# Subtracting the maximum in an attention kernel: the matmul that starts three score banks gives way to copies of the maxima by VectorE and ScalarE

## The chip, the core and the metric

The kernel runs on one core of a Trainium2 chip. The metric is the device time of one execution in microseconds (us); before the change it is 1791.03 us, the median of 3 runs (1790.49 to 1791.81).

## What is computed

One transformer block: self-attention, cross-attention and a gated feed-forward part, each behind a layer norm and with a residual sum, for 8 batches of 256 rows of width 128. The context has 1601 rows of width 96 for each batch; there are 16 heads of width 64. Cut to the step that matters:

```
h = _layernorm(x, g2, b2)
q = (h @ wq2);  k = (cond @ wk2);  v = (cond @ wv2)        # 16 heads of 64
attn = jnp.einsum('bqhd,bkhd->bhqk', q, k) * scale
attn = jax.nn.softmax(attn, axis=-1)
out = jnp.einsum('bhqk,bkhd->bqhd', attn, v) @ wo2 + bo2
x = out + x
```

## The kernel before, in words

**Pairs and tiles.** The cross-attention (stage CROSS) takes about three quarters of the time. Its work is 64 pairs, numbered g = 0 to 63: 8 batches, and 8 pairs of heads (`hp` 0 to 7) in each. A pair has 512 columns (2 heads of 256 queries) and goes through the context in CT = 13 tiles of 128 rows. For each tile, TensorE makes the scores in one of three PSUM banks (`s_ps`, NSB = 3), ScalarE makes the exponential twice (`p_32`, and rounded, `p_hi`, lines 880 and 881), VectorE makes the low part `p_lo = p_32 - p_hi` (line 1172), and TensorE multiplies the values by `p_hi` twice and by `p_lo` once (lines 1640 to 1643, and for the last tile 1630 and 1634) into one bank that all 13 tiles add to.

**Score banks.** Tiles 0, 1 and 2 of a pair start a bank each; each later tile adds to the bank of the tile three before it, because the kernel keeps differences of keys (`x_stat`, line 1614, four matmuls of 256 columns). The softmax needs the column's maximum subtracted. This is done once for each bank, at tiles 0, 1 and 2: a matmul of 512 columns (line 1609) multiplies a matrix `ones0`, which is 1 in one row, by `ct_hi`, whose row 96 holds minus the maximum, and so writes that row to all 128 partitions of the bank. It starts the accumulation (`start=True`).

**Where the maxima come from.** Two pairs ahead, TensorE makes 16 groups of scores (line 1578, banks `mx_ps`, two in turn) and VectorE reduces each (`mxp`, line 1153), then all of them (`negm`, line 1163). Group n+2 is written to the bank of group n, so its matmul waits until VectorE has read group n. In step t of a pair (t = 0 to 12) come these groups: step 9 has 10 and 11, step 10 has 12, step 11 has 13, step 12 has 14 and 15. At the start of the next pair SyncE's queue issues four transfers (line 528) that lay `negm` out as the row of `ct_hi`.

**The order of the work.** Every engine runs a list in program order, with semaphores between them. In step t, TensorE makes the scores of tile t+3, then the maxima, then the values of tile t; ScalarE the exponentials of tile t+2 and then its copies; VectorE the low part of tile t+1 and then the maxima. The scores of tiles 0, 1 and 2 of the next pair are so made in steps 10, 11 and 12 of the present one. In four of the steps, TensorE, ScalarE and SyncE also make and move keys for the next pair (`kap`: lines 1367, 796 and 536); the scores of the next pair's tile 0 wait for the first of these transfers, `kap_in[0]`. At a batch boundary (hp 7) SyncE also issues the 8 larger transfers of the next batch's key differences (line 546) and three short ones (lines 506 to 508). In pairs with hp 3, VectorE also copies the next batch's transposed context (line 983, in steps 5, 7, 9 and 11). In pairs with hp 4 to 6, GpSimd makes differences (lines 673 to 688).

Of the kernel before, what the change touches and what calls it, by code (L numbers as in the profile page):

```python
# [34 lines left out]
F32 = mybir.dt.float32  # L35
# [81 lines left out]
def build(nc, x, ctx, w, out):  # L117
# [15 lines left out]
    with ExitStack() as stack:  # L133
# [6 lines left out]
        def sem(name):  # L140
            return stack.enter_context(nc.semaphore(name))
# [56 lines left out]
        def flat(t):  # L198
# [7 lines left out]
        dk_hi = flat(raw[:, 1:3]).bitcast(F32R)  # L206
        dk_lo = flat(w1[:])

        CT_A = 11
        ct32 = wt.rearrange("p a c d -> p (a c d)")[0:DC, SKP:SKP + CT_A * P]  # L210
        ct32_end = sb("ct32_end", [DC, (CT - CT_A) * P])
# [32 lines left out]
            sem(n) for n in ("wr_ready", "wr_done", "wk_done", "diff_done", "d_ready", "dhi_done", "dlo_done",  # L244
                             "kap_ready", "kap_done", "qr_ready", "qr_done"))
        c32_done, c32_diff = sem("c32_done"), sem("c32_diff")
        kap_in = [sem(f"kap_in{n}") for n in range(2)]
        d_in = [sem(f"d_in{n}") for n in range(4)]
        end_in = sem("end_in")
# [37 lines left out]
        def tile_ahead(st, pr, t, n, last):  # L287

            nxt = pr.next((t + n) // st.nt, last)
            return (nxt, (t + n) % st.nt) if nxt else None  # L290
# [133 lines left out]
        def dcols(n):  # L424

            return slice(DGROUPS[n][0] * P, (DGROUPS[n][-1] + 1) * P)
# [83 lines left out]
        def mrows(sp, st):  # L510
# [19 lines left out]
            def kap_rows(pr, n, parts=range(4)):  # L530
# [4 lines left out]
                for i in parts:  # L535
                    sp.dma_start(x_stat[i][DC:P, KAP_IN[n]].bitcast(F32),
                                 kap[QROWS * i:QROWS * i + QROWS, KAP_IN[n]].bitcast(F32)).then_inc(kap_in[n], 16)

            def d_rows(b, n, parts=(x_old, x_new)):

                sp.wait_ge(dhi_done, 4 * b + n + 1)
                if b > 0:
                    sp.wait_ge(s["scores_ready"], (b * NP_ - 1) * CT + DGROUPS[n][-1] + 1)
                src = dk_hi[0:DC, dcols(n)].bitcast(F32).rearrange("p (o c) -> p o c", o=1).to_broadcast([DC, 2, dwidth(n)])
                for dst in parts:
                    sp.dma_start(dst[0:DC, :, dcols(n)].bitcast(F32), src).then_inc(d_in[n], 16)

            def body(pr, last):
# [7 lines left out]
                if st is CROSS:  # L556
                    after = pr.next(1, last)
                    new = pr.hp == NP_ - 1 and not last
                    if after and pr.g > 0:
                        row(after)  # L560
                    if new:
                        load_end(sp, pr.b + 1, (pr.bs + 1) % 2)
                        d_rows(pr.b + 1, 0)
                        d_rows(pr.b + 1, 1)
                    if after:
                        kap_rows(after, 0)
                    if after and pr.g == 0:
                        row(after)
                    if new:
                        d_rows(pr.b + 1, 2)  # L570
                    k = st.slot(pr.hp, CT - 1)
                    sp.wait_ge(s["exp_done"], (pr.g + 1) * CT)
                    sp.dma_start(p_lo[sh.CLAST:sh.CLAST + LEFT, k, :].bitcast(F32),
                                 p_hi[TWICE:sh.CLAST, k, :].bitcast(F32)).then_inc(s["prow_in"], 16)
                    if new:
                        d_rows(pr.b + 1, 3)
                    if after:
                        kap_rows(after, 1)
                    return
# [214 lines left out]
        def _(act):  # L794
# [20 lines left out]
            def d_high(n, b, bank):  # L815
# [3 lines left out]
                act.wait_ge(d_ready, b * 4 + n + 1)  # L819
                copy(dk_hi[0:DC, dcols(n)], bank[0:DC, 0:dwidth(n)]).then_inc(dhi_done, 1)  # L820

            def kap_copy(pr, n, bank):

                act.wait_ge(kap_ready, 4 * pr.g + n + 1)
                copy(kap[:, dcols(n)], bank[:, 0:dwidth(n)]).then_inc(kap_done, 1)
# [40 lines left out]
            def attention(st):  # L866
# [17 lines left out]
                def body(pr, last):  # L884
                    steps, nxt = plan(st, pr, last)
                    for t in range(st.nt):
# [2 lines left out]
                        ahead = tile_ahead(st, pr, t, LEAD_ACT, last)  # L889
                        if ahead:  # L890
                            exponentials(*ahead)
                        for what, arg in steps[t]:
                            if what == "z":
                                z_parts(st, pr.b + 1, (pr.bs + 1) % 2, z_bank[st])
# [76 lines left out]
        def _(dve):  # L971
            v = nc.vector

            def d_low(n, b, bank):

                dve.wait_ge(dhi_done, b * 4 + n + 1)
                v.tensor_tensor(out=dk_lo[0:DC, dcols(n)], in0=bank[0:DC, 0:dwidth(n)],
                                in1=dk_hi[0:DC, dcols(n)].bitcast(F32), op=ALU.subtract).then_inc(dlo_done, 1)

            def context_copy(n, b, bank):  # L980

# [183 lines left out]
            def attention(st):  # L1165
# [9 lines left out]
                def body(pr, last):  # L1175
                    steps, nxt = plan(st, pr, last)
                    for t in range(st.nt):
                        ahead = tile_ahead(st, pr, t, LEAD_DVE, last)
                        if ahead:
                            low_part(*ahead)  # L1180
                        for what, arg in steps[t]:
# [139 lines left out]
        def _(pe):  # L1321
# [260 lines left out]
            def attention(st):  # L1582
                s = S[st.name]

                def scores(pr, t):
# [17 lines left out]
                    if pr.hp == 0:  # L1603
                        for n in range(4):
                            if t == DGROUPS[n][0]:
                                pe.wait_ge(d_in[n], 16 * D_DMAS * (pr.b + 1))
                    if t < NSB:

                        mm(dst[:], ones0[:], ct_hi[:, kp, m_row(pr)], start=True, stop=False)  # L1609

                    for part, q in enumerate((q_hi, q_lo)):
                        for hh in range(PAIR):
                            h = slice(hh * SQ, hh * SQ + SQ)
                            ins = mm(dst[:, h], x_stat[2 * hh + part][:, c], q[:, k, h], start=False, stop=(part, hh) == (1, 1),  # L1614
                                     skip_group_check=t >= NSB)
                    ins.then_inc(s["scores_ready"], 1)

                def values(pr, t):
# [229 lines left out]
```

## Time and profile before

| what | value |
|---|---|
| median of 3 runs | 1791.03 us (1790.49 to 1791.81) |
| the profiled execution, its time | 1791.98 us |
| its span (first to last instruction) | 1789.8 us |
| granted TensorE clock, mean | 1.0 |
| TensorE matmuls, busy | 1768.4 us (99%) |
| VectorE busy | 1453.7 us (81%) |
| ScalarE busy | 1448.2 us (81%) |
| GpSimd busy | 441.0 us (25%) |
| DMA moved | 90.16 MB, mean 50 GB/s |

Busy time is the time in which an engine executes, as the profile sees it; matmuls are pipelined, so each row's duration is longer than the distance to the next one, and it is the distance of starts that tells what a matmul costs. The same holds for VectorE and ScalarE, where an instruction begins some hundredths of a us before the end of the one ahead. The idle time shown in brackets ends with the instruction of its row, and the arrow names what released it. The cross stage lies between about 361 and 1747 us of the span.

### The profile page before, as it was taken

What the parts mean: (1) busy time and instruction counts of PE and PEld (TensorE: products, weight loads), DVE (VectorE), ACT (ScalarE), POOL (GpSimd) and SP (SyncE); (2) the same over time, 40 slices, a digit from 0 to 9 for tenths busy, and PEclk for the clock granted to TensorE, in tenths of its full rate; (3) what the DMA queues carried; (4) which work ended last, traced back from release to release, by engine and by line L of the source; (5) the groups of instructions that cost most, each with busy time, mean ns of one, the idle gap of its engine ahead of it and who ended that gap; (6) DMA issues with size and microseconds to landing.
All of it is one profiled execution on the core that took longest, in us unless ns stands there. A gap on an engine that the chain in (4) does not pass through costs nothing.

```text
span 1789.8 us, 32265 instructions
## 1 busy us (share of the span) xinstructions
PE 1768.4 (99%) x10746; PEld 1532.0 (86%) x10746; DVE 1453.7 (81%) x2907; ACT 1448.2 (81%) x3164; POOL 441.0 (25%) x487
## 2 busy tenths in 40 slices
PE   8999999999999999999999999999999999999999
PEld 7888888878888888888888888888888888888877
DVE  6777777778888888888888888888888888888864
ACT  4778888868888887888888888888888888888883
POOL 1343333312230241024102421241223022301001
PEclk9999999999999999999999999999999999999999
DMA  5000010221123213212421141114111411131110
GB/s 131 1 2 2 9 34 2 39 52 40 39 70 86 45 40 86 66 41 47 100 52 40 39 112 40 39 42 120 40 40 43 116 40 40 40 98 39 40 39 24
DMA packets 137250, 90.16 MB, mean 50 GB/s; under 512 B 100160, under 2 KB 113344, under 8 KB 137088
## 3 DMA queue, kind: packets, MB, share of 16 engines
q1 hardware_dynamic: 136672, 87.98, 22.1%
q8 instruction: 88, 1.44, 0.3%
q14 instruction: 74, 0.61, 0.1%
q10 hardware_dynamic: 416, 0.13, 0.0%
HBM read 11.08 MB, written 1.05 MB: 7 GB/s over the span
## 4 chain that ended last, share of the span: by engine, by line
PE 92%; DMA 2%; SPq 2%; DVE 1%; ACT 1%; issue 1%; POOL 0%; ACTq 0%; DVEq 0%; POOLq 0%
PE bank L1614 21%; PE bank L1640 11%; PE bank L1643 11%; PE bank L1641 11%; PE bank L1578 10%; PE bank L1534 6%; PE bank L1609 3%; PE bank L1367 3%; PE bank L1574 2%; PE bank L1555 2%; PE bank L1557 2%; PE bank L1556 2%; PE bank L1595 2%; DMA x_new<-wt 2%; PE bank L1596 1%; PE bank L1597 1%
## 5 line engine op out<-in xcount | busy, mean ns | idle before, releaser
L1172 DVE TENSOR_TENSOR p_lo<-p,p_hi 128x512 fp32r<-128x512 f32 (+1 forms) x960 | 688.6, 718 | 11.1 <-ACT p_hi L881 10.3
L1153 DVE TENSOR_REDUCE mxp<-bank 128x1 f32<-128x400 f32 (+1 forms) x1024 | 560.6, 569 | 143.1 <-PE bank L1578 132.1
L880 ACT ACTIVATE p<-bank 128x512 f32<-128x512 f32 x960 | 587.9, 612 | 16.9 <-PE bank L1614 14.3
L881 ACT ACTIVATE p_hi<-bank 128x512 fp32r<-128x512 f32 x960 | 596.3, 621 | 0.0
L1578 PE MATMUL bank<-ct_hi,q_hi 96*128 96x400 f32 (+1 forms) x1024 | 320.0, 353 | 2.7 <-DVE mxp L1153 2.6
L745 POOL TENSOR_TENSOR o_sum<-o_sb,o_sum 128x256 f32<-128x256 f32 x112 | 89.3, 798 | 942.2 <-ACT o_sb L847 942.2
L1640 PE MATMUL bank<-p_hi,cn_hi 128*97 128x512 f32 x768 | 312.1, 406 | 0.4 <-ACT u_sb L796 0.4
L1643 PE MATMUL bank<-p_lo,cn_hi 128*97 128x512 f32 x768 | 302.8, 394 | 0.2 <-DVE p_lo L1172 0.2
L1641 PE MATMUL bank<-p_hi,cn_lo 128*97 128x512 f32 x768 | 301.7, 393 | 0.0
L1614 PE MATMUL bank<-q_lo,a_both 128*128 128x256 f32 x832 | 234.0, 281 | 0.0
L1614 PE MATMUL bank<-q_hi,x_new 128*128 128x256 f32 x832 | 233.8, 281 | 0.0
L1614 PE MATMUL bank<-q_hi,a_both 128*128 128x256 f32 x832 | 233.5, 281 | 0.0
L1614 PE MATMUL bank<-q_lo,x_new 128*128 128x256 f32 x832 | 233.4, 281 | 0.0
L1614 PEld LDWEIGHTS bank<-q_hi,a_both 128*128 128x128 f32 x832 | 156.8, 188 | 51.5
L1614 PEld LDWEIGHTS bank<-q_hi,x_new 128*128 128x128 f32 x832 | 157.0, 189 | 36.7
L1578 PEld LDWEIGHTS bank<-ct_hi,q_hi 96*128 96x128 f32 x1024 | 176.7, 189 | 7.4 <-DVE mxp L1153 5.3
L796 ACT ACTIVATE wt<-bank 128x512 fp32r<-128x512 f32 (+3 forms) x259 | 134.8, 520 | 55.5 <-PE bank L1367 45.9
L1643 PEld LDWEIGHTS bank<-p_lo,cn_hi 128*97 128x97 f32 x768 | 124.5, 162 | 53.7 <-DVE p_lo L1172 0.9
L847 ACT ACTIVATE o_sb<-bank,rden 128x128 f32<-128x128 f32 x512 | 145.8, 371 | 28.1 <-DVE rden L1094 22.6
L1614 PEld LDWEIGHTS bank<-q_lo,x_new 128*128 128x128 f32 x832 | 156.5, 188 | 0.0
L1614 PEld LDWEIGHTS bank<-q_lo,a_both 128*128 128x128 f32 x832 | 156.5, 188 | 0.0
L1137 DVE TENSOR_TENSOR q_lo<-bank,q_hi 128x512 fp32r<-128x512 f32 (+1 forms) x128 | 88.2, 689 | 83.9 <-ACT q_hi L796 83.7
(153 smaller groups left out, 2830.2 us busy)
## 6 DMA issues: line engine op xcount, KB each, us to landing
x_new<-wt SPq DMA_DIRECT2D x128, 112.0 KB, 2.2
a_both<-wt SPq DMA_DIRECT2D x128, 112.0 KB, 2.2
x_new<-wt SPq DMA_DIRECT2D x128, 96.0 KB, 2.1
a_both<-wt SPq DMA_DIRECT2D x128, 96.0 KB, 2.1
x_new<-raw SPq DMA_DIRECT2D x16, 384.0 KB, 5.2
a_both<-raw SPq DMA_DIRECT2D x16, 384.0 KB, 4.5
craw<-in_ctx SPq DMA_DIRECT2D x8, 576.0 KB
q_hi<-negm SPq DMA_DIRECT2D x256, 0.5 KB, 2.0
```

Source lines behind the costliest of these rows:

```text
L796: return nc.scalar.activation(dst, src, ACT.Copy)
L847: i = nc.scalar.activation(o_sb[:, hh, j, :], bank[:, j * (D + 2):j * (D + 2) + D], ACT.Copy, scale=rden[:, QT * hh + j:QT * hh + j + 1])
L880: nc.scalar.activation(p_32[0:kr, k, :], s_ps[bank][0:kr, :], ACT.Exp, scale=SCALE)
L881: nc.scalar.activation(p_hi[0:kr, k, :], s_ps[bank][0:kr, :], ACT.Exp, scale=SCALE).then_inc(s["exp_done"], 1)
L1153: v.tensor_reduce(mxp[:, k, n // 4, n % 4:n % 4 + 1], mx[n % len(mx)][:, 0:MXW[n % 4]], AX.X, ALU.max).then_inc(s["mx_read"], 1)
L1172: v.tensor_tensor(out=p_lo[0:kr, k, :], in0=p_32[0:kr, k, :], in1=p_hi[0:kr, k, :].bitcast(F32), op=ALU.subtract).then_inc(s["plo_done"], 1)
L1534: ins = mm(bank[:, j * (D + 2):(j + 1) * (D + 2)], u_sb[0:st.drows, hp % 2, c:c + P], bm[0:st.drows, h, :], start=True, stop=True)
L1578: ins = mm(mx[n % len(mx)][:, 0:xw], q_hi[0:DC, k, c:c + P], ct_hi[0:DC, kp, x0:x0 + xw], start=True, stop=True)
L1614: ins = mm(dst[:, h], x_stat[2 * hh + part][:, c], q[:, k, h], start=False, stop=(part, hh) == (1, 1), skip_group_check=t >= NSB)
L1640: mm(dst, vh, p_hi[0:kr, k, :], start=t == 0, stop=False)
L1641: mm(dst, vl, p_hi[0:kr, k, :], start=False, stop=False)
L1643: mm(dst, vh, p_lo[0:kr, k, :], start=False, stop=t == st.nt - 1).then_inc(s["pv_done"], 1)
```

## The change

For all pairs from g = 2 on (PLAIN = 2), the matmul of line 1609 goes. In its place:

- SyncE, behind the four row transfers, waits for them and issues `spread_row`: the row, 2 KB, to 16 partitions of a buffer. Later it waits for that and issues `spread_rest`: from these 16 to the other 112 partitions. The buffers `mb` are two tiles of the self-attention, `zn_hi` and `zn_lo`, free by then, used in turn.
- The three score banks are filled from the buffer by copies of 128x512, which are called seeds here: tile 0's by VectorE at the start of step 9, tile 1's by ScalarE in step 9 behind its exponentials, tile 2's by VectorE at the start of step 11. Each waits for the buffer and for the exponentials that read the bank last.
- TensorE waits for the seed (`seeded[t]`) and adds its four matmuls to what is there.

```diff
+        mb = [t.rearrange("p a q c -> p (a q c)").bitcast(F32) for t in (zn_hi, zn_lo)]
+        FAN = 8
+        PLAIN = 2
+        SEED_BY = ('dve', 'act', 'dve')
+        SEED_STEP = {0: 9, 1: 10, 2: 11}
...
+            def spread_row(pr):
+
+                sp.wait_ge(s["mrow_in"][pr.hp % st.nq], (pr.g // st.nq + 1) * 64)
+                dst, first = mb[pr.g % 2], P // FAN
+                src = ct_hi[AUG:AUG + 1, pr.bs % 2, m_row(pr)].bitcast(F32).rearrange("p (o c) -> p o c", o=1).to_broadcast([1, first, W])
+                sp.dma_start(dst[0:first], src).then_inc(mb_first[pr.g % 2], 16)
+
+            def spread_rest(pr):
+
+                dst, first = mb[pr.g % 2], P // FAN
+                sp.wait_ge(mb_first[pr.g % 2], 16 * (pr.g // 2))
+                src = dst[0:first].rearrange("p (o c) -> p o c", o=1).to_broadcast([first, FAN - 1, W])
+                sp.dma_start(dst[first:P], src).then_inc(mb_in[pr.g % 2], 16)
...
+                    spread = after and after.g >= PLAIN
                     if new:
                         load_end(sp, pr.b + 1, (pr.bs + 1) % 2)
+                    if spread:
+                        spread_row(after)
+                    if new:
                         d_rows(pr.b + 1, 0)
                         d_rows(pr.b + 1, 1)
+                    if spread:
+                        spread_rest(after)
                     if after:
                         kap_rows(after, 0)
...
+            def seed_scores(pr, t):
+
+                act.wait_ge(mb_in[pr.g % 2], 16 * (pr.g // 2))
+                act.wait_ge(S["cross"]["exp_done"], pr.g * CT + t - NSB + 1)
+                copy(s_ps[CROSS.bank(pr.g, t)][:], mb[pr.g % 2]).then_inc(seeded[t], 1)
...
                         if ahead:
                             exponentials(*ahead)
+                        after = pr.next(1, last)
+                        if st is CROSS and after and after.g >= PLAIN:
+                            n = t + LEAD_ACT + NSB - CT
+                            if n >= 0 and n < NSB and SEED_BY[n] == "act":
+                                seed_scores(after, n)
...
+            def seed_scores(pr, t):
+
+                dve.wait_ge(mb_in[pr.g % 2], 16 * (pr.g // 2))
+                dve.wait_ge(S["cross"]["exp_done"], pr.g * CT + t - NSB + 1)
+                v.tensor_copy(s_ps[CROSS.bank(pr.g, t)][:], mb[pr.g % 2]).then_inc(seeded[t], 1)
...
+                        if st is CROSS and after and after.g >= PLAIN:
+                            for n in range(NSB):
+                                if t == SEED_STEP[n] and SEED_BY[n] == "dve":
+                                    seed_scores(after, n)
                         if ahead:
                             low_part(*ahead)
...
-                    if t < NSB:
-
+                    if t < NSB and pr.g < PLAIN:
                         mm(dst[:], ones0[:], ct_hi[:, kp, m_row(pr)], start=True, stop=False)
+                    if t < NSB and pr.g >= PLAIN:
+
+                        pe.wait_ge(seeded[t], pr.g - PLAIN + 1)
```

The first place where instructions move is VectorE's list in steps 9 to 12 of pair 8 (hp 0 of the second batch). `p_lo` is the low part (tiles 10, 11, 12 in turn, the last with 65 partitions), `mxp` the maxima of the groups 10 to 13. Before:

```order
L1153 TENSOR_REDUCE mxp<-bank5 128x1
L1172 TENSOR_TENSOR p_lo<-p_32,p_hi 128x512
L1153 TENSOR_REDUCE mxp<-bank4 128x1
L1153 TENSOR_REDUCE mxp<-bank5 128x1
L1172 TENSOR_TENSOR p_lo<-p_32,p_hi 128x512
L1153 TENSOR_REDUCE mxp<-bank4 128x1
L1172 TENSOR_TENSOR p_lo<-p_32,p_hi 65x512
L1153 TENSOR_REDUCE mxp<-bank5 128x1
```

And the same place in the changed kernel:

```order
L1199 TENSOR_REDUCE mxp<-bank5 128x1
L1024 COPY bank0<-zn_lo 128x512
L1218 TENSOR_TENSOR p_lo<-p_32,p_hi 128x512
L1199 TENSOR_REDUCE mxp<-bank4 128x1
L1199 TENSOR_REDUCE mxp<-bank5 128x1
L1218 TENSOR_TENSOR p_lo<-p_32,p_hi 128x512
L1199 TENSOR_REDUCE mxp<-bank4 128x1
L1024 COPY bank2<-zn_lo 128x512
L1218 TENSOR_TENSOR p_lo<-p_32,p_hi 65x512
L1199 TENSOR_REDUCE mxp<-bank5 128x1
```

The two copies stand ahead of the low parts of tiles 10 and 12, and everything behind them in VectorE's list comes after them.

The second place is SyncE's list at a batch boundary, after the row of the maxima (`ct_hi<-negm`). `a_both<-raw` and `x_new<-raw` are the next batch's key differences, `a_both<-wt` and `x_new<-wt` the keys `kap` for which the next pair's tile 0 waits. Before:

```order
L528 DMA ct_hi<-negm 1x128x1 x4
L506 DMA cn_end<-cn_hi 65x98
L507 DMA cn_end<-cn_lo 2x98
L508 DMA cn_hi<-cn_lo 63x98
L546 DMA a_both<-raw 96x2x384
L546 DMA x_new<-raw 96x2x384
L546 DMA a_both<-raw 96x2x512
L546 DMA x_new<-raw 96x2x512
L536 DMA a_both<-wt 32x896 x2
L536 DMA x_new<-wt 32x896 x2
```

And in the changed kernel:

```order
L537 DMA ct_hi<-negm 1x128x1 x4
L515 DMA cn_end<-cn_hi 65x98
L516 DMA cn_end<-cn_lo 2x98
L517 DMA cn_hi<-cn_lo 63x98
L553 DMA zn_hi<-ct_hi 16x1x512
L569 DMA a_both<-raw 96x2x384
L569 DMA x_new<-raw 96x2x384
L569 DMA a_both<-raw 96x2x512
L569 DMA x_new<-raw 96x2x512
L560 DMA zn_hi<-zn_hi 112x1x512
L545 DMA a_both<-wt 32x896 x2
L545 DMA x_new<-wt 32x896 x2
```

Both spread transfers stand ahead of the keys `kap`; in the pairs within a batch they stand there too, directly one behind the other.

## Rows read from the trace of the kernel before

**Rows 1.** The page: busy time, share of the span and instructions.

```profile
PE 1768.4 (99%) x10746; PEld 1532.0 (86%) x10746; DVE 1453.7 (81%) x2907; ACT 1448.2 (81%) x3164; POOL 441.0 (25%) x487
```

**Rows 2.** Groups of instructions, 400 to 1740 us: xcount | busy, mean ns | idle before.

```profile
L1609 PE MATMUL bank<-ct_hi,ones 97*128 97x512 f32 x186 | 75.2, 405 | 6.9 <-DMA x_new<-wt 6.4 <-ACT p_hi L881 0.5
L983 DVE COPY wt<-bank 96x512 f32<-96x512 f32 x14 | 9.6, 687 | 5.5 <-ACT ct_hi L796 4.7
```

**Rows 3.** Timeline of TensorE, pair 8, steps 10 and 12; last row pair 9: start us, us, instruction.

```profile
562.45 0.40 PE L1609 MATMUL bank<-ct_hi,ones 97*128 97x512 f32 x1
562.69 0.29 PE L1614 MATMUL bank<-q_hi,a_both 128*128 128x256 f32 x1
...
563.16 0.35 PE L1578 MATMUL bank<-ct_hi,q_hi 96*128 96x402 f32 x1
...
565.75 0.39 PE L1609 MATMUL bank<-ct_hi,ones 97*128 97x512 f32 x1
...
566.45 0.53 PE L1578 MATMUL bank<-ct_hi,q_hi 96*128 96x400 f32 x2
...
583.67 0.40 PE L1609 MATMUL bank<-ct_hi,ones 97*128 97x512 f32 x1
```

**Rows 4.** Timeline of VectorE, pair 8, steps 9 to 11.

```profile
560.79 0.68 DVE L1172 TENSOR_TENSOR p_lo<-p,p_hi 128x512 fp32r<-128x512 f32 x1
561.77 1.06 DVE L1153 TENSOR_REDUCE mxp<-bank 128x1 f32<-128x400 f32 x2 [0.30 <-PE bank L1578]
...
563.54 0.58 DVE L1153 TENSOR_REDUCE mxp<-bank 128x1 f32<-128x402 f32 x1
...
565.26 0.57 DVE L1153 TENSOR_REDUCE mxp<-bank 128x1 f32<-128x400 f32 x1 [0.55 <-PE bank L1578]
```

**Rows 5.** Timeline of VectorE and TensorE in the first stage: a matmul released by a maximum.

```profile
353.24 1.05 DVE L1153 TENSOR_REDUCE mxp<-bank 128x1 f32<-128x402 f32 x2
353.86 0.45 PE L1578 MATMUL bank<-ct_hi,q_hi 96*128 96x400 f32 x1 [0.30 <-DVE mxp L1153]
```

**Rows 6.** Timeline of VectorE and TensorE, pair 30 (hp 6), steps 8 to 10.

```profile
1036.02 1.30 DVE L1172 TENSOR_TENSOR p_lo<-p,p_hi 128x512 fp32r<-128x512 f32 x1
1037.24 0.56 DVE L1153 TENSOR_REDUCE mxp<-bank 128x1 f32<-128x400 f32 x1
...
1038.39 1.04 DVE L1153 TENSOR_REDUCE mxp<-bank 128x1 f32<-128x400 f32 x2
...
1039.57 0.35 PE L1578 MATMUL bank<-ct_hi,q_hi 96*128 96x402 f32 x1
```

**Rows 7.** Timeline of GpSimd, pair 30, steps 7 and 8.

```profile
1035.35 1.42 POOL L688 TENSOR_TENSOR w<-wt,raw 96x512 fp32r<-96x512 f32 x1 [0.30 <-PE bank L1367]
```

**Rows 8.** Timeline of VectorE and TensorE, pair 11 (hp 3), steps 9 to 12.

```profile
626.39 1.04 DVE L1153 TENSOR_REDUCE mxp<-bank 128x1 f32<-128x400 f32 x2
...
627.82 0.68 DVE L1172 TENSOR_TENSOR p_lo<-p,p_hi 128x512 fp32r<-128x512 f32 x1
628.42 0.57 DVE L1153 TENSOR_REDUCE mxp<-bank 128x1 f32<-128x402 f32 x1
...
631.53 0.53 PE L1578 MATMUL bank<-ct_hi,q_hi 96*128 96x400 f32 x2
```

**Rows 9.** Timeline of SyncE's queue, pair 9: the row of the maxima and the first keys `kap`.

```profile
568.12 3.23 SPq L528 DMA_DIRECT2D ct_hi<-negm  x4
579.18 1.20 SPq L536 DMA_DIRECT2D a_both<-wt  x2
```

**Rows 10.** DMA issues, 400 to 1740 us: xcount, KB each, median us to landing.

```profile
x_new<-wt SPq DMA_DIRECT2D x124, 112.0 KB, 2.2
...
x_new<-raw SPq DMA_DIRECT2D x7, 288.0 KB, 3.8
```

**Rows 11.** A 1 us stretch of boundary pair 31; the last figures are PEclk, DMA share, GB/s.

```profile
1052.00:1053.00 1.00, 1.00 (x9) 0.89 (x8) 0.88 (x2) 1.00 (x3) 0.33 (x1) 1.00 1.01 303
```

**Rows 12.** Timeline of TensorE at the end of pair 31.

```profile
1060.97 0.47 PE L1609 MATMUL bank<-ct_hi,ones 97*128 97x512 f32 x1 [0.78 <-DMA x_new<-wt]
```

More of the change, by code:

```diff
@@ L246, in build @@
         c32_done, c32_diff = sem("c32_done"), sem("c32_diff")
+        seeded = [sem(f"seeded{t}") for t in range(NSB)]
+        mb_in = [sem(f"mb_in{k}") for k in range(2)]
+        mb_first = [sem(f"mb_first{k}") for k in range(2)]
         kap_in = [sem(f"kap_in{n}") for n in range(2)]
@@ L1178, in body @@
                         ahead = tile_ahead(st, pr, t, LEAD_DVE, last)
+                        after = pr.next(1, last)
+                        if st is CROSS and after and after.g >= PLAIN:
+                            for n in range(NSB):
+                                if t == SEED_STEP[n] and SEED_BY[n] == "dve":
+                                    seed_scores(after, n)
                         if ahead:
@@ L1614, in scores @@
                             ins = mm(dst[:, h], x_stat[2 * hh + part][:, c], q[:, k, h], start=False, stop=(part, hh) == (1, 1),
-                                     skip_group_check=t >= NSB)
+                                     skip_group_check=t >= NSB or pr.g >= PLAIN)
                     ins.then_inc(s["scores_ready"], 1)
```

## The prediction

> **What bounds the kernel.** I read the page first: TensorE's matmuls are busy 99% of the span, VectorE and ScalarE 81% each [rows 1]. So what counts is what a matmul takes from the next one's start, not its listed duration. The groups say where TensorE still waits: 6.9 us in 186 of the matmuls that the change touches, nearly all for the keys' transfer [rows 2]. Then the timelines of one ordinary pair: TensorE runs without a gap [rows 3], and VectorE idles 0.30 us in step 9 and 0.55 us in step 11, each time for a matmul of the maxima [rows 4]. VectorE has room, but in small pieces, just where the copies are put. A matmul removed is therefore worth its whole distance, unless VectorE becomes late in steps 9 to 12.
>
> **What is removed.** In pairs 2 to 63, 3 matmuls of 512 columns each: 186. In pair 8 the next matmul starts 0.24 us after the first of them (562.45 to 562.69), and the third one's successor group stands 0.70 us behind it with four score matmuls of together 0.47 us between, so 0.23 us [rows 3]. I take 0.235 us: 0.705 us a pair, 62 pairs, **43.7 us**, all of it on TensorE's path. The 6.9 us of waits do not go away: the keys are awaited at the same place.
>
> **What is added on TensorE.** Three waits on seeds. I cost a met wait at nothing; the cover is the lead of the seeds, below.
>
> **ScalarE's seed.** One copy of 128x512 in step 9. VectorE's copy of 512 columns lasts 687 ns [rows 2]; ScalarE's is near that. ScalarE idles 19% of the span [rows 1], some 4 us in a pair of 21.2 us (562.45 to 583.67 [rows 3]). Tile 1's scores begin a step and a half later. Cost 0. If that room were gone, the exponential of tile 12 would come late by at most 0.7 us, and it is needed only in step 12.
>
> **VectorE's seeds.** What one costs is the distance it puts between its neighbours. No row shows a copy from SBUF into PSUM. Nearest rows: the low part of 512 columns lasts 0.68 us, but the next instruction follows after 0.60 us where it need not wait (627.82 to 628.42 [rows 8]); a maximum over 400 columns, started back to back, takes some 0.49 us (two in 1.06 us, one of them in 0.57) [rows 4]; the copy out of PSUM lasts 0.69 us [rows 2]; with GpSimd at work a low part took 1.30 us, the next starting 1.22 us later [rows 6, 7]. So the bounds are 0.49 and 1.22 us, and I take **0.60 us**, the low part's, which has as many columns and an output as wide.
>
> Pair 8, worked through. VectorE was free for tile 10's low part at 560.79 [rows 4]. Now the seed starts there, the low part at 561.39, group 10's maximum at 561.99 (before 561.77: 0.30 us of the delay falls into the wait, the rest stays), group 11's at 562.48, tile 11's low part at 562.97, group 12's maximum at 563.57 (before 563.54), the second seed at 564.06, tile 12's low part at 564.66, group 13's maximum at 565.26, exactly where it stood. TensorE meanwhile is 0.24, 0.47 and 0.70 us early after the three removed matmuls. The seeds are done near 561.45 and 564.75, against 562.45 and 565.28 (565.75 less 0.47), when TensorE wants the banks: no wait. Group 12's matmul, at 563.16 before, comes at 562.92 and needs group 10's maximum, which ends at 562.55: no wait. Group 15's matmul is the second at 566.45, so 566.63 [rows 3]; it comes at 565.93 and needs group 13's, which ends at 565.83. From the end of a maximum to the released matmul the trace has 0.06 us, and that matmul then takes 0.10 us longer (353.24 + 0.56 to 353.86, 0.45 for 0.35 us) [rows 5]; I count 0.15. So 0.05 us of wait, **2.1 us** in 41 ordinary pairs (62 less 21). The low parts are in no danger: tile 10's ended at 561.47, the values of that tile come behind 563.16. What is late next is VectorE's low part in step 12 by some tenths relative to TensorE, and its later waits for maxima take that.
>
> Pair 30, hp 6, GpSimd at work until about 1038 us: VectorE has no idle time in step 9, and its first maximum starts at 1038.39; now at 1038.99, to 1039.55. Group 12's matmul stood at 1039.57 and would come at 1039.33 [rows 6]: a wait of 0.37. Carrying on with the same distances, group 13's maximum ends at 1042.83, and group 15's matmul, 3.47 - 0.47 us behind group 12's [rows 3] and so at 1042.70, waits 0.28. Together 0.65 us, 7 pairs, **4.6 us**. The pairs with hp 5 have the same overlap but more earlier idle time: between 0.05 and 0.65, I take 0.3, **2.1 us**.
>
> Pair 11, hp 3, where VectorE also copies context: group 12's maximum goes from 628.42 to 629.02; seed, low part and group 13's follow at 629.50, 630.10 and 630.70, to 631.27. Group 15's matmul, 631.71 before (0.18 after 631.53), comes at 631.01 [rows 8]: 0.41 us, 7 pairs, **2.9 us**.
>
> **SyncE's transfers.** Within a batch: the rows are issued from 568.12 on, the last near 570.8, and land within 2.2 us as the keys do [rows 9, 10]; 32 KB to 16 partitions then 2.5 us with its issue, 224 KB to the rest 3.0 us (112 KB takes 2.2, 288 KB under load 3.8 [rows 10]): there at about 578.5. VectorE asks near 581.3 (560.79 of pair 8 and 21.2 us, less 0.7): 2.8 us early. The keys are issued at 579.18 [rows 9], behind it. Cost 0; each bound of the two transfers (2.2 and 3.8) keeps that sign (at 3.8 each, 580.6). At the 7 batch boundaries the queue is full at 303 GB/s [rows 11], and the 256 KB ahead of the keys take 0.86 us of it. The keys decide there: TensorE waited 0.78 us for them in pair 31 [rows 12], in others not at all. Bounds 0 and 0.86 us each, I take 0.6: **4.2 us**.
>
> **Sum.** 43.7 - (2.1 + 4.6 + 2.1 + 2.9 + 4.2) = 27.8 us. The profiled execution took 1791.98 us, so 1764.2; the median of the runs is 0.95 us lower, so **1763 us**.
>
> **A rule against trace.** Rows show that a low part, two inputs in SBUF, is stretched while GpSimd works, to 1.30 us, and maxima out of PSUM are not (1.04 us for two in pair 30, as elsewhere) [rows 4, 6, 7]; a copy into PSUM with one input could belong to either. The Trainium skill (SBUF — State Buffer, "SBUF: two separate sides") says that VectorE and GpSimd lock a shared port pair only for VectorE instructions in a two-port mode or with two SBUF inputs, and (VectorE: DVE Perf Modes, "Why PSUM operands drop a tier") that a PSUM operand excludes the two-port mode. By that rule the seeds keep 0.60 us beside GpSimd, and the trace agrees for the maxima. Without it, one seed in each hp 5 and hp 6 pair at 1.22 us would cost 14 times 0.6, 8.7 us more: 1772.
>
> **Rivals.** (a) *Everything is covered*: the copies take 0.49 us like a maximum and the boundary keys have room. Then no wait is left worth counting: 1791.0 - 43.7 = 1747. For: every size of a wait above but the boundaries' hangs on 0.60 us; against: in hp 6, 0.11 us less a copy leaves most of the 0.65 us.
>
> (b) *VectorE is the bound in every pair*: the copies do not overlap their neighbours and cost the 0.69 us of the copy's duration [rows 2]. As VectorE's list from the first seed to group 13's maximum has no idle time left, both copies count: 0.18 us more in each of 62 pairs, 11 us: 1774.
>
> (c) *Slower*: the same mechanism at the far bound, copies into PSUM of 1.0 us or more. At 1.0 us, 2 times 0.4 us in 62 pairs is 50 us: 1813. It decides from 0.60 + 27.8 / 124 = 0.82 us a copy. For: a low part does reach 1.22 [rows 6]; against: only beside GpSimd, and no 512-column instruction of VectorE does so alone.
>
> (d) *The buffer comes late*: VectorE and ScalarE stand at the seeds, with low parts and exponentials behind them. Up to 2.8 us costs nothing, then every us costs 62, so from 2.8 + 27.8 / 62 = 3.25 us the change loses; at 4 us, 1.2 times 62, 74 us: 1763 + 74 = 1837. Against: both transfers would have to take 4.8 us each, and 288 KB under load take 3.8 [rows 10].
>
> (e) *No change*: the two transfers ahead push the keys back by some 0.95 us in every pair (0.5 us of room: four issues of 0.6 us from 579.18, the last one's start at 581.0 and 2.2 us to land, so 583.2, against 583.67 [rows 3, 9, 10]; beyond that, 0.45 us of delay eats the 27.8 us), and all is waited away: 1790. Against: the 224 KB have landed before the keys are issued.
>
> **Chances.** Forecast 0.45; (a) 0.2; (b) 0.18; (e) 0.05; (c) 0.08; (d) 0.04. The measurement can tell about 0.2% (3.6 us) from no change. Faster: forecast, (a) and (b), 0.83; same 0.05; slower 0.12. The range goes from all covered, 1747, past (b) with the rule's 8.7 us in doubt, 1782; it leaves out (c), (d) and (e), 0.17.
>
> **What would show it.** Line 1609 down to 6 matmuls; TensorE still at 98 to 99%; VectorE's copy at about 0.68 us with 0.60 us to the next; small waits of TensorE for `mxp` in step 12 and, in hp 6, step 10; waits for keys at the boundaries grown; no wait of VectorE for a DMA. A wait of a copy for a DMA, or copies of over 0.8 us, would prove me wrong; so would a TensorE that waits for the seeds themselves.

## The result

| | before | changed kernel |
|---|---|---|
| median of the runs beside each other | 1791.0 us (6 runs, 1789.87 to 1794.72) | 1779.99 us (6 runs, 1775.76 to 1783.47) |
| the profiled execution, its time and span | 1791.98 and 1789.8 us | 1782.05 and 1780.1 us |
| granted TensorE clock, mean | 1.0 | 0.995 |

The ratio is 0.9937, 95% interval 0.9921 to 0.9953. The kernel is 11 us faster, where the forecast of 1763 promised 28. It lies inside the range (1747 to 1782), but not for a reason that the range was drawn for: its upper end came from dearer copies, and the copies cost what was predicted. The direction and most of the terms hold. One term, that of the batch boundaries, is nearly five times as large as predicted; in the profiled execution it is 16 us dearer, of the 17 that are missing between the medians.

### The profile page after: what moved, and what is told of

It is laid out like the page before. It is cut to its first block, busy times and chain, and to the rows that moved or that the text cites. A ratio compares the mean times of both kernels' runs of the same rounds, so it can differ in the third digit from the quotient of the medians.

```text
span 1780.1 us, 32568 instructions
## 1 busy us (share of the span) xinstructions
PE 1743.9 (98%) x10560; PEld 1501.2 (84%) x10560; DVE 1511.9 (85%) x3031; ACT 1486.2 (83%) x3226; POOL 435.1 (24%) x487
## 3 DMA queue, kind: packets, MB, share of 16 engines
q8 instruction: 88, 1.44, 0.3%
## 4 chain that ended last, share of the span: by engine, by line
PE 82%; DVE 8%; SPq 3%; DMA 3%; ACT 2%; issue 2%; POOL 0%; ACTq 0%; DVEq 0%; POOLq 0%
PE bank L1667 18%; PE bank L1693 10%; PE bank L1629 10%; PE bank L1696 9%; PE bank L1694 9%; PE bank L1585 6%; DVE mxp L1199 3%; DVE p_lo L1218 3%; PE bank L1418 2%; DMA x_new<-wt 2%; PE bank L1625 2%; SPq L545 2%; PE bank L1606 2%; PE bank L1608 2%; PE bank L1607 2%; PE bank L1646 2%
## 5 line engine op out<-in xcount | busy, mean ns | idle before, releaser
L1629 PE MATMUL bank<-ct_hi,q_hi 96*128 96x400 f32 (+1 forms) x1024 | 328.9, 359 | 3.9 <-DVE mxp L1199 2.6
L1667 PE MATMUL bank<-q_hi,a_both 128*128 128x256 f32 x832 | 235.9, 284 | 20.2 <-DMA x_new<-wt 16.8
L1629 PEld LDWEIGHTS bank<-ct_hi,q_hi 96*128 96x128 f32 x1024 | 180.5, 189 | 17.8 <-DVE mxp L1199 14.1
```

The source lines that it names most:

```text
L1629: ins = mm(mx[n % len(mx)][:, 0:xw], q_hi[0:DC, k, c:c + P], ct_hi[0:DC, kp, x0:x0 + xw], start=True, stop=True)
```

## The profile after

The page of the changed kernel: its span, busy time and the shares of the chain of waits.

```profile
span 1780.1 us, 32568 instructions
PE 1743.9 (98%) x10560; PEld 1501.2 (84%) x10560; DVE 1511.9 (85%) x3031; ACT 1486.2 (83%) x3226; POOL 435.1 (24%) x487
PE 82%; DVE 8%; SPq 3%; DMA 3%; ACT 2%; issue 2%; POOL 0%; ACTq 0%; DVEq 0%; POOLq 0%
```

Against [rows 1] there are 186 matmuls fewer, 124 instructions more on VectorE and 62 more on ScalarE. The groups of the cross stage (400 to 1740 us; busy us, mean ns, then idle us before them and what ended it):

```profile
L1667 PE MATMUL bank<-q_hi,a_both 128*128 128x256 f32 x814 | 230.7, 283 | 20.2 <-DMA x_new<-wt 16.8 <-ACT p_hi L916 2.9 <-DVE bank L1024 0.3
L1629 PEld LDWEIGHTS bank<-ct_hi,q_hi 96*128 96x128 f32 x976 | 172.4, 189 | 12.4 <-DVE mxp L1199 9.2
L1024 DVE COPY bank<-zn_hi 128x512 f32<-128x512 f32 x62 | 42.4, 684 | 11.6 <-DMA zn_hi<-zn_hi 11.6
L1024 DVE COPY bank<-zn_lo 128x512 f32<-128x512 f32 x62 | 42.3, 683 | 0.8 <-ACT p_hi L916 0.8
L825 ACT ACTIVATE bank<-zn_hi 128x512 f32<-128x512 f32 x31 | 18.7, 602 | 10.9 <-DMA zn_hi<-zn_hi 8.7
```

The wait for keys was 6.4 us at the removed matmul [rows 2]; now it stands at the first score matmul and is 16.8 us. TensorE waits 0.3 us for a seed. PEld is TensorE's weight load; the maxima's waits for VectorE (`mxp`) show there. Only `zn_hi` is awaited: pairs 8, 16, ... 56, which follow a batch boundary, have even numbers and use it. The waits of the whole stretch, in us, times and the longest, say how often:

```profile
PE bank L1667 <- DMA x_new<-wt: 16.8, 12, 2.5
DVE bank L1024 <- DMA zn_hi<-zn_hi: 11.6, 7, 2.0
PEld bank L1629 <- DVE mxp L1199: 9.2, 34, 0.4
ACT bank L825 <- DMA zn_hi<-zn_hi: 8.7, 7, 1.6
```

The seven waits for `zn_hi` are the seven boundaries. In an ordinary pair VectorE's copies cost what was worked out. Its timeline in pair 8, steps 9 to 11 (start, duration, instruction), answers to [rows 4]:

```profile
564.54 0.68 DVE L1024 COPY bank<-zn_lo 128x512 f32<-128x512 f32 x1
565.14 0.68 DVE L1218 TENSOR_TENSOR p_lo<-p,p_hi 128x512 fp32r<-128x512 f32 x1
565.74 1.05 DVE L1199 TENSOR_REDUCE mxp<-bank 128x1 f32<-128x400 f32 x2
...
567.79 0.68 DVE L1024 COPY bank<-zn_lo 128x512 f32<-128x512 f32 x1
568.38 0.68 DVE L1218 TENSOR_TENSOR p_lo<-p,p_hi 65x512 fp32r<-65x512 f32 x1
```

A seed lasts 0.68 us and the next instruction starts 0.60 us behind its start (564.54 to 565.14), and 0.59 (567.79 to 568.38).

**By pairs.** The distance between the last value matmuls of successive pairs (the ones that read `p_lo` and `cn_end`) gives each pair's length in both traces. It is the most useful view here:

| pairs | length before | length after | gain a pair | so lost of 0.705 | predicted loss |
|---|---|---|---|---|---|
| hp 0, 1, 2, 4 | 21.18 to 21.23 | 20.50 | 0.68 to 0.71 | 0.0 | 0.05 |
| hp 3 | 22.6 | 22.32 | 0.29 | 0.41 | 0.41 |
| hp 5 | 21.38 | 21.10 | 0.28 | 0.42 | 0.3 |
| hp 6 | 21.23 | 21.10 | 0.15 | 0.55 | 0.65 |
| hp 7, the 7 boundaries | 21.15 to 22.22 | 22.28 to 24.69 | -2.14 (mean) | 2.85 | 0.6 |

The values are those of undisturbed pairs. In either trace some others have a chance wait of 0.4 to 1.25 us, most of them for keys. Outside the boundaries, pairs 1 to 63 gain 26.6 us net; the boundaries lose 15.0; together 11.6. The first pair itself ends 1.9 us later (396.4 us for 394.5): in the self-attention part this execution was at half clock once, from 38.8 us on, at the end of a wait of 1.83 us. The change does not touch that part, and a fall at the same place, 39 to 41 us, is in the traces of five of the variants below.

**At a boundary.** SyncE's queue in pair 31 of the changed kernel (start, duration of the issue, transfer):

```profile
1043.94 0.56 SPq L553 DMA_DIRECT2D zn_hi<-ct_hi  x1
1044.60 0.69 SPq L569 DMA_DIRECT2D a_both<-raw  x1
1045.33 0.63 SPq L569 DMA_DIRECT2D x_new<-raw  x1
...
1046.69 0.96 SPq L569 DMA_DIRECT2D x_new<-raw  x1
1047.69 1.55 SPq L560 DMA_DIRECT2D zn_hi<-zn_hi  x1
1049.34 3.30 SPq L545 DMA_DIRECT2D a_both<-wt  x2
1052.68 1.23 SPq L545 DMA_DIRECT2D x_new<-wt  x2
```

and the same queue before the change:

```profile
1049.60 0.70 SPq L546 DMA_DIRECT2D a_both<-raw  x1
...
1051.76 0.86 SPq L546 DMA_DIRECT2D x_new<-raw  x1
1054.02 1.22 SPq L536 DMA_DIRECT2D a_both<-wt  x2
1055.29 1.22 SPq L536 DMA_DIRECT2D x_new<-wt  x2
```

Before, the queue stood idle 1.40 us between the differences and the keys (1051.76 + 0.86 to 1054.02): the keys' issue waited for the keys. Now the fifth large issue takes 1.55 us, the keys' first two 3.30 us instead of 1.22 (3.1 to 3.7 in the seven boundaries; before, 1.2 or 1.3 in four of them and 2.2 to 2.5 in three). Counted from the pair's start, the keys' issue begins at 11.6 to 12.4 us in the seven boundaries (before: 10.53 to 10.57), and the fourth ends at 16.2 to 17.1 (13.1 to 14.3). TensorE wants the keys at 16.7 us in both kernels. It waits 2.14, 2.55, 2.08, 2.40, 1.59, 2.45 and 2.07 us, together 15.3; in the same places of the kernel before, 1.8. (The view puts the last, 2.07, down to the exponentials, but it ended 0.35 us behind the landing of the last keys, as the other six did.)

What follows on TensorE in pair 31, timeline:

```profile
1056.04 0.55 PE L1667 MATMUL bank<-q_hi,a_both 128*128 128x256 f32 x1 [2.40 <-DMA x_new<-wt]
...
1057.57 0.63 PE L1693 MATMUL bank<-p_hi,cn_hi 128*97 128x512 f32 x1
1058.00 0.63 PE L1694 MATMUL bank<-p_hi,cn_lo 128*97 128x512 f32 x1
...
1059.78 0.40 PE L1693 MATMUL bank<-p_hi,cn_hi 128*97 128x512 f32 x1
1060.01 0.39 PE L1694 MATMUL bank<-p_hi,cn_lo 128*97 128x512 f32 x1
```

and the stretches of 1 us around it (the last three figures are the granted clock, DMA share and GB/s):

```profile
1055.00:1056.00 1.00, 0.00 (x0) 0.00 (x0) 1.00 (x3) 0.60 (x2) 0.00 (x0) 1.00 0.68 174
1056.00:1057.00 1.00, 0.96 (x4) 1.00 (x5) 0.84 (x2) 0.00 (x0) 0.00 (x0) 0.51 1.00 283
1058.00:1059.00 1.00, 1.00 (x4) 0.75 (x3) 1.00 (x3) 0.96 (x3) 0.00 (x0) 0.50 0.89 266
1059.00:1060.00 1.00, 1.00 (x7) 0.92 (x6) 0.39 (x2) 0.89 (x3) 0.00 (x0) 0.78 1.01 281
1060.00:1061.00 1.00, 1.00 (x8) 0.88 (x7) 1.00 (x2) 0.88 (x2) 0.00 (x0) 1.00 0.68 181
```

The wait is not the end of it. When the keys come, the granted clock is 0.50, which is 1.2 instead of 2.4 GHz. A matmul of 512 columns starts 0.43 us behind the last (1057.57 to 1058.00) instead of 0.23 (1059.78 to 1060.01). That costs about 1.7 us: 1.00 us less 0.50 in three stretches and 0.2 in the fourth. This happened in 4 of the 7 boundaries (pairs 7, 31, 47 and 55). The Trainium skill (TensorE: Matmul & The Clock Gate, "What's actually happening") puts it that the slow clock is the default and activity lifts it. The trace agrees in these four places, where the engine had stood idle for 2.07 to 2.45 us; in pair 15 it had for 2.55 us and the clock stayed.

So the boundaries account for themselves: 15.3 us of waits less 1.8 before, plus 4 times 1.7 for the clock, less the gain of 7 times 0.705, is 15.4 us; the two traces differ by 15.0.

## The experiments

Two theories at first. T: the two spread transfers on SyncE's queue push back the keys at the boundaries, and that is what is missing. V: the missing gain is lost on VectorE, whose copies cost more than was taken. The first four kernels tell them apart; each is timed beside the kernel before. "Boundaries" below are the seven pairs with hp 7 that end a batch, compared with the same pairs of the kernel before, each in its profiled execution. Three dots stand for lines left out.

**Transfers alone.** Both spread transfers stay where they are; nothing is seeded, the matmul of `ones0` remains, and the buffers are read by no one.

```diff
-                        if st is CROSS and after and after.g >= PLAIN:
+                        if False:
...
-                    if t < NSB and pr.g < PLAIN:
+                    if t < NSB:
                         mm(dst[:], ones0[:], ct_hi[:, kp, m_row(pr)], start=True, stop=False)
```

> The maxima are spread to 128 partitions for pairs 2 to 63 as in the change, but nothing reads the buffer: no seeds, and the matmul of line 1609 stays in all pairs (before a buffer is written again SyncE waits for its last transfer, long done). Theory T (the two spread transfers hold up SyncE's queue at the 7 batch boundaries, and TensorE waits there for the keys): 2.2 to 2.8 us more in each boundary pair, nothing elsewhere, 1791 + 15 to 20 = 1806 to 1811 us. Theory V (the missing gain is lost on VectorE, where the copies cost more than I took): 1791 us, as before.

Measured: 1805.45 us (1803.28 to 1808.13) beside 1789.73, ratio 1.0092 (1.0075 to 1.0108). By pairs, the boundaries are 1.71, 1.67, 2.54, 1.04, 2.44, 1.10 and 1.25 us longer, 11.8 together; the rest is unchanged within what pairs differ by chance. (The profiled executions differ by 12.5 us, the medians by 15.7.) Theory T had asked for 2.2 to 2.8 us a boundary and 1806 to 1811; V, for no change, is wrong. SyncE's queue at a boundary of this kernel, the one with the longest issues (3.0 to 3.6 us for the keys' first two in the other six):

```profile
1059.95 1.44 SPq L562 DMA_DIRECT2D zn_hi<-zn_hi  x1
1061.49 3.90 SPq L545 DMA_DIRECT2D a_both<-wt  x2
1065.43 1.22 SPq L545 DMA_DIRECT2D x_new<-wt  x2
```

The stretched issues are there without a single seed. T holds for the waits. In this execution the clock stayed at 1.00 behind all seven waits, the longest included. TensorE's timeline, and the stretch after it:

```profile
894.70 0.47 PE L1661 MATMUL bank<-ct_hi,ones 97*128 97x512 f32 x1 [2.77 <-DMA x_new<-wt]
```

```profile
895.00:896.00 1.00, 1.00 (x8) 0.89 (x7) 0.13 (x1) 0.02 (x1) 0.00 (x0) 1.00 0.93 291
```

**Seeds alone.** The buffers are filled for pairs 2 and 3 and never again, so the seeds of all later pairs copy the maxima of those; everything else is in place (the seeds' waits for the buffer ask for the first filling). What it leaves out is the other pairs' maxima and their transfers.

```diff
-                    spread = after and after.g >= PLAIN
+                    spread = after and after.g in (PLAIN, PLAIN + 1)
```

> The spread transfers are made for pairs 2 and 3 only; all later seeds read those two buffers, so the maxima of the other pairs are left out. Seeds and waits of the engines are as in the change. Theory T: 7 boundaries times 2.8 us better than the change, 1760 us; of 43.7 us about 10 are left to VectorE's waits in pairs with hp 3, 5 and 6. Theory V: 1780 us, as the change.

Measured: 1761.19 us (1758.63 to 1763.1), ratio 0.9841 (0.9826 to 0.9855). The seven boundaries now gain 1.5 us together instead of losing 15.0; hp 3, 5 and 6 gain 0.30, 0.28 and 0.15 us as in the change. V, which asked for 1780, falls: the seeds cost what was predicted. Without its boundary term the forecast's sum is a gain of 32.0 us; measured are 28.5. Of the missing 3.5 us, 3.1 lie in one boundary of the profiled execution, pair 23: it is 2.4 us longer than before instead of 0.7 shorter, though no spread transfer was on the queue. Its keys came late all the same, and the clock fell behind that wait too (granted 0.85 in the stretch from 878 us, then 0.50). TensorE's timeline, and a stretch after it:

```profile
877.85 0.36 PE L1667 MATMUL bank<-q_hi,a_both 128*128 128x256 f32 x1 [1.80 <-DMA x_new<-wt]
```

```profile
879.00:880.00 1.00, 1.00 (x4) 0.65 (x3) 1.00 (x3) 0.96 (x3) 0.00 (x0) 0.50 0.90 257
```

So a boundary can lose this much by chance, without the transfers.

**The matmul kept behind a boundary.** Pairs with hp 0 keep the matmul and are not spread; all others as in the change.

```diff
+        SEEDED = [g for g in range(PLAIN, B * NP_) if g % NP_]
...
-                    spread = after and after.g >= PLAIN
+                    spread = after and after.g in SEEDED
...
-                    if t < NSB and pr.g < PLAIN:
+                    if t < NSB and pr.g not in SEEDED:
```

> As the change, but the first pair of each batch (hp 0) keeps the matmul and is not seeded, so no spread transfer is issued at a boundary. Theory T: the boundary pairs go back to their time before, 15 us less than the change: 1765 us. Theory V: 55 of 62 pairs keep their loss, and 7 pairs lose their gain or loss: 1780 to 1785 us.

Measured: 1766.01 us (1764.0 to 1770.76), ratio 0.9872 (0.9856 to 0.9889). As theory T asked (1765). The boundaries' sum is 0.03 us, the mean clock 1.0. It was run again beside other kernels later: 1767.39 us, ratio 0.9875 (0.9857 to 0.9893), the boundaries' sum 1.7 us.

> The second experiment's kernel once more, beside the last one on the same chip, for the comparison: 1766 us.

Against the kernel before beside it, it gains 23.7 us, and 22.2 the second time, where the change gains 11.0: seven pairs less in the scheme make the change 11 to 13 us better.

**All seeds on ScalarE.** If VectorE's 0.60 us a seed is what hp 3, 5 and 6 lose, those pairs should gain it back.

```diff
-        SEED_BY = ('dve', 'act', 'dve')
+        SEED_BY = ('act', 'act', 'act')
```

> All three seeds by ScalarE (steps 8, 9 and 10, behind its exponentials). Theory T: the boundaries stay as in the change, and only VectorE's waits in hp 3, 5 and 6 go (0.4, 0.4 and 0.55 us a pair, 9.5 us together): 1770 us. Theory V: most of the missing gain comes back: 1755 us or less. If ScalarE comes late with three copies of 0.5 us more, 1780 or above.

Measured: 1815.91 us (1814.45 to 1816.88), ratio 1.0147 (1.0132 to 1.0162). The 1770 of theory T was wrong by its sign; what came is the case named last, ScalarE late with three copies, and dearer than the "1780 or above" put beside it. Most pairs within a batch are 0.1 to 0.2 us longer than before the change (four of the seven behind a boundary keep their gain of 0.7), the boundaries 24.7 us in sum. ScalarE's timeline in pair 8 of this kernel:

```profile
565.95 0.60 ACT L916 ACTIVATE p_hi<-bank 128x512 fp32r<-128x512 f32 x1
566.64 0.60 ACT L825 ACTIVATE bank<-zn_lo 128x512 f32<-128x512 f32 x1
567.18 0.37 ACT L825 ACTIVATE wt<-bank 128x256 fp32r<-128x256 f32 x1
```

Two exponentials in a row start 0.48 us apart (565.47 to 565.95 there). A seed waits until the last one has ended, as it overwrites the bank that was read (the kernel's wait for `exp_done`): from 565.95 the instruction behind the seed starts 1.23 us later, so a seed costs some 0.75 us of ScalarE's list. The waits of the cross stage show where that goes:

```profile
DVE p_lo L1218 <- ACT p_hi L916: 85.5, 90, 2.9
PEld bank L1667 <- ACT p_hi L916: 21.3, 46, 0.6
```

The exponentials come late, VectorE waits for them, and TensorE for both. ScalarE was busy 81% of the span like VectorE [rows 1], but its idle time does not lie where the seeds stand. In the kernel before, its list runs without a gap from tile 10's exponentials (559.43) to tile 12's, and then idles 0.91 us:

```profile
562.12 0.63 ACT L881 ACTIVATE p_hi<-bank 128x512 fp32r<-128x512 f32 x1
563.66 0.76 ACT L796 ACTIVATE q_lo<-bank 32x256 fp32r<-32x256 f32 x2 [0.91 <-PE bank L1379]
```

Three seeds at 0.75 us want 2.25 us there.

**Keys first.** If only the keys matter, the large spread transfer can go behind their first issues at a boundary.

```diff
-                    if spread:
+                    if spread and not new:
                         spread_rest(after)
                     if after:
                         kap_rows(after, 0)
+                    if spread and new:
+                        spread_rest(after)
```

> As the change (1780 us), but at a batch boundary the second spread transfer (224 KB) is issued behind the first four transfers of keys instead of ahead of them. If the place in SyncE's list is what counts (theory T, by order), the keys come as before and the boundary pairs lose some 2 us each: 1765 us, less what VectorE and ScalarE then wait for the buffer, up to 2 us a boundary, so 1765 to 1780. If the first transfer, ahead of the key differences, or the mere number of transfers does it, 1778 to 1782.

Measured: 1800.51 us (1799.52 to 1802.63) beside 1789.16, ratio 1.0067 (1.0052 to 1.0082): slower than either case expected (1765 to 1780, 1778 to 1782). The keys' first issue is back at 10.53 to 10.8 us, but now the buffer comes too late. Its waits in the cross stage:

```profile
DVE bank L1026 <- DMA zn_hi<-zn_hi: 32.6, 7, 5.0
ACT bank L827 <- DMA zn_hi<-zn_hi: 29.7, 7, 4.5
PE bank L1669 <- DVE bank L1026: 27.5, 8, 4.2
```

TensorE waits 3.3 to 4.2 us in each of the seven boundaries, the clock falls to half in or behind every one of these waits (mean 0.989), and the boundaries are 37 us longer in sum. Keys and buffer are both wanted within 2 us, and in neither order did the queue bring both in time.

**What in the transfers costs.** Two variants of the kernel with the transfers alone: the second transfer with 16 rows instead of 112 (32 KB instead of 224), and with 112 rows of 512 bytes (56 KB).

```diff
+                sp.dma_start(dst[first:2 * first], dst[0:first])
```

> As the first experiment (transfers only, matmul kept, 1805 us), but the second spread transfer writes 16 partitions instead of 112: 16 rows of 2 KB. The same number of transfers in the same places, an eighth of the bytes and of the rows. If the amount fills the queue, the boundary pairs are back: 1791 us. If issuing two more transfers ahead of the keys is the cause, 1805 us as there.

```diff
+                src = dst[0:first, 0:P].rearrange("p (o c) -> p o c", o=1).to_broadcast([first, FAN - 1, P])
+                sp.dma_start(dst[first:P, 0:P], src)
```

> As the first experiment, but the second spread transfer writes 512 B of each of the 112 partitions instead of 2 KB: all rows, a quarter of the bytes (56 KB). If bytes are what delays the keys, about a quarter of the loss with 224 KB is left: 1794 us. If the number of rows is, the loss stays: 1803 to 1807 us.

Measured: 1795.38 us, ratio 1.0035 (1.0022 to 1.0048), and 1795.88 us, ratio 1.0041 (1.0026 to 1.0056). The boundaries lose 0.53 and 0.69 us each instead of 1.68. So 192 KB less make 1.15 us less, and 168 KB less 1.0 us, about 0.6 us for 100 KB (170 GB/s), whatever the number of rows: 16 rows lose no more than 112, and of the expectations those by bytes (1791 and 1794) come nearest, 4 and 2 us low. What the two issues cost by themselves no run isolates. A straight line through the three kernels (64, 88 and 256 KB in both transfers) leaves 0.15 us at no bytes. What can be seen of the issues is that the first key differences are issued 0.65 us later in the pairs that start alike (7, 15, 31 and 47 of the 16-row kernel: 6.80 to 6.82 us from the pair's start, for 6.15) and land 0.63 to 0.71 us later. The queue with 16 rows:

```profile
1054.01 1.36 SPq L561 DMA_DIRECT2D zn_hi<-zn_hi  x1
1055.47 1.99 SPq L545 DMA_DIRECT2D a_both<-wt  x2
1057.50 1.23 SPq L545 DMA_DIRECT2D x_new<-wt  x2
```

The issue behind the four large ones takes 1.36 us with 32 KB, and 1.44 with 224: its length does not come from its own bytes, so presumably from what is outstanding ahead of it. The next two take 1.99 instead of 3.90; that goes with the 192 KB less.

**A better split of the seeds.** On the kernel that keeps the matmul behind a boundary, first tile 2's seed goes to ScalarE in every pair, then only in hp 3, 5 and 6, where VectorE was short.

```diff
-        SEED_BY = ('dve', 'act', 'dve')
+        SEED_BY = ('dve', 'act', 'act')
```

> As the second experiment (matmul kept in hp 0 pairs, 1766 us), with tile 2's seed on ScalarE too, in step 10 behind its last exponentials; VectorE keeps tile 0's. If VectorE's chain from the first seed to group 13's maximum makes the waits in hp 3, 5 and 6, those fall from 0.4, 0.4 and 0.55 us to about 0, 0.2 and 0.35: 1761 us. If two seeds already make ScalarE's exponentials late, as three did: 1780 us or more.

```diff
+        def seed_by(pr, n):
+            return 'act' if n == 1 or (n == 2 and pr.hp in (3, 5, 6)) else 'dve'
```

> As the second experiment (matmul kept in hp 0 pairs), with tile 2's seed on ScalarE only where the present pair has hp 3, 5 or 6, where VectorE's list was full, and on VectorE elsewhere. Theory T with VectorE's local waits: ordinary pairs keep their 0.70 us, those with hp 3, 5 and 6 gain 0.3, 0.13 and 0.23 us more each: 4.6 us less than the second experiment, 1761 us against 1766. If the waits in those pairs have another cause, no difference.

Measured: 1763.3 us, ratio 0.9853 (0.9836 to 0.9869), and 1761.04 us (1759.39 to 1766.13), ratio 0.9843 (0.9823 to 0.9862). In the first, hp 3, 5 and 6 gain about 0.6, 0.4 and 0.4 us (from 0.29, 0.28 and 0.15), but pairs with hp 1 and 2 only 0.5 to 0.6 instead of 0.7. The second keeps most of both: hp 3 gains 0.7, hp 5 0.5, hp 6 0.37, and hp 4 behind hp 3 falls to about 0.5. That their waits come from VectorE's list is so shown. The last version beats the kernel before by 28.6 us and the change by some 1% (0.9843 to 0.9937, each to the kernel before). Against the kernel with the first split (1767.39 us beside it), its 6 us lie at the edge of what the two intervals tell apart; the lengths of the pairs show it more plainly.

## Why the prediction was right and where it was wrong

**The removed matmuls** are worth what they were taken for: 0.68 to 0.71 us in a pair that waits for nothing. The waits for keys that stood at them did stay, as said.

**The seeds on VectorE** cost 0.60 us start to start with a duration of 0.68, the low part's value, and no wait is left in an ordinary pair (0.05 was taken). Within a batch the mechanism was right. In hp 3 the loss is 0.41 us as worked out from the timeline, in hp 6 0.55 for 0.65, in hp 5 0.42 for 0.3. The three terms come to 2.9, 3.9 and 2.9 us where 2.9, 4.6 and 2.1 were predicted: 9.7 against 9.6, the closeness of the sum in part luck, as hp 5 was taken too low and hp 6 too high. TensorE's waits for `mxp` are 9.2 us in 34 places. Rivals (b), VectorE the bound in every pair, and (c), seeds of 1 us, are refuted by this distance; so is (a), since the waits in hp 3, 5 and 6 are there. What the Trainium skill says of VectorE and GpSimd (SBUF — State Buffer, "SBUF: two separate sides") would leave such a copy alone, and the trace agrees: of VectorE's 124 seeds, 20 ran while GpSimd was at work (in pairs with hp 4 to 6), and they lasted 676 to 685 ns like the rest, though a low part beside GpSimd took 1.30 [rows 6]. The rows with the means (684 and 683 ns) are above.

**ScalarE's seed** costs nothing visible when it is one. That ScalarE's idle 19% [rows 1] would take more was a later mistake: with three the kernel is 26 us behind the one before.

**The step that failed is "SyncE's transfers", its boundary term.** It priced the two transfers by 256 KB at the 303 GB/s of a full queue, so at most 0.86 us of delay for the keys, and took 0.6. Measured it is 2.85 us a boundary, 20 us instead of 4.2. Four things made it too small:

- *The issues.* A queue's issue is not always 0.6 us. SyncE had 1.40 us of room ahead of the keys in pair 31; two more issues, the second one stretched, use it up. They put the keys 1.1 to 1.9 us later, and with the keys' own four issues the last one ends 1.9 to 3.9 us later. I counted bytes, and not what the added issues do to the list.
- *The bytes.* They cost about 0.6 us for 100 KB in the kernels with the transfers alone, nearly twice what 303 GB/s gives, so the bound of 0.86 us was none: the transfers alone made a boundary 1.68 us longer on average. How these 1.68 us divide between issues and bytes stays open.
- *The slack.* [Rows 12] showed 0.78 us of wait in one boundary, so the keys were already on the edge, and I still left room for a part of the 0.86 us to be hidden. In pair 31 TensorE got the keys 1.6 us later (19.1 us from the pair's start for 17.5).
- *The clock.* A wait of about 2 us was priced at 2 us; in 4 of 7 places it cost 1.7 us more. That is 6.8 us of the profiled execution, and a matter of chance: the six runs of the changed kernel have a mean clock of 0.993 to 0.999, and the one at 0.999 took 1775.76 us, the one at 0.993 1783.47.

The terms leave 2.5 us of the profiled execution over (43.7 less 20.0, 9.7 and the 11.6 gained): pair 1, 0.7 us longer by a wait for keys, and chance waits.

Of the rivals, (e), keys pushed back by the transfers, named the right mechanism and the wrong place: within a batch it costs nothing. (d), a late buffer, is real at the boundaries only: VectorE waited 11.6 us for it in seven places, and its first seed there ended 16.9 to 17.8 us from the pair's start, where TensorE wanted the bank at 16.7. TensorE's wait for the keys, to 18.3 to 19.3 us, covers that; had the keys been in time, some 0.2 to 1.1 us of wait would have been left. With the keys first the buffer becomes the bound itself. I had said that no wait of VectorE for a DMA would be seen, and that one would prove me wrong; there are those seven.

The two theories' test leaves this: the transfers alone cost 11.8 us in the boundaries; with the seeds alone six of the seven are as long as before or shorter, and one is longer, by late keys and the clock. The sum of the change's boundary, 2.85, is 1.9 us of added waits and 1.0 us of clock on average. **What stays open** is why the clock fell behind a wait of 1.80 us (pair 23, seeds alone) or 2.07 (pair 55) and not behind 2.55 (pair 15) or 2.77 (transfers alone), and what made the keys of that pair 23 late.

## What to carry to other kernels

- Before a transfer is put on a queue, find the busiest stretch of that queue and who waits behind it; a scheme that is free in 55 of 62 places can lose half its gain in seven. Leaving those seven to the old way was worth 11 to 13 us, more than any tuning of the rest.
- In an in-order list, cost an added instruction by the distance it puts between its neighbours, and pair by pair where they differ; an engine's idle share says nothing of the steps in question (three copies on ScalarE at 81% busy lost all the gain and more).
- Price a wait of about 2 us on TensorE with the slow clock that may follow, here 1.7 us again in 4 places of 7.

## What the runs showed of the hardware

- An issue on SyncE's queue took 0.6 to 0.7 us with little outstanding, 1.15 to 1.75 us as the fifth behind four large ones (two of 288 KB and two of 384; 1.36 us even when it moved only 32 KB), and the keys' first two together 3.3 us instead of 1.2 in pair 31. The more is outstanding, the longer an issue held the queue's list, and with it everything behind.
- The granted clock fell from 1.0 to 0.5 behind waits of 2.07 to 2.45 us in 4 boundaries of one execution, and in or behind all seven of 3.3 to 4.2 us with the keys first; it fell behind one of 1.80 us with the seeds alone, and stayed at 1.0 behind others of up to 2.77 us.
- A copy of 128x512 from SBUF into PSUM takes 684 ns on VectorE and 602 on ScalarE. It costs VectorE's list 0.60 us, and ScalarE's 0.75 us where it has to wait for the end of the exponential ahead of it, which reads the bank.
